# A two-layer graph network kernel: head-by-head products, late sums ahead of scores, zeroing on Scalar, source constants in PSUM

**Trace summary.** How to read it: one execution, slowest core, us unless ns; L and a number is a source line. 1 busy time by engine, 2 the same in 40 slices (tenths; PEclk the granted TensorE clock), 3 DMA queues, 4 the chain that set the end, 5 groups by cost and what they waited for, 6 DMA issues and landing times.

```text
span 1723.8 us, 28369 instructions
## 1 busy us (share of the span) xinstructions
PE 1339.5 (78%) x8020; PEld 821.6 (48%) x8020; DVE 1223.2 (71%) x2844; ACT 660.5 (38%) x1707; POOL 1223.3 (71%) x1277
## 2 busy tenths in 40 slices
PE   4267788888888888653898887888878888788886
PEld 2123332323333333332566665666656666566665
DVE  7578898787899798765776666566665656566663
ACT  3478776877511112222432223232233322333221
POOL 3377777777777677752777777777777777777774
PEclk8677799878989899755899999899989999999998
DMA  3333333333333233321332223322233222332231
GB/s 108 76 72 75 75 76 75 74 74 75 76 72 79 67 77 79 76 64 27 83 80 75 72 74 83 78 75 73 73 83 78 74 72 75 83 78 73 72 77 46
DMA packets 144216, 128.17 MB, mean 74 GB/s; under 512 B 54323, under 2 KB 122675, under 8 KB 144052
## 3 DMA queue, kind: packets, MB, share of 16 engines
q0 software_dynamic: 40192, 86.90, 20.7%
q1 hardware_dynamic: 103428, 39.31, 8.7%
q10 hardware_dynamic: 432, 0.07, 0.0%
HBM read 120.92 MB, written 5.22 MB: 73 GB/s over the span
## 4 chain that ended last, share of the span: by engine, by line
POOL 40%; issue 15%; DVE 9%; PE 4%; SPq 2%; DMA 1%; DVEq 1%; ACT 1%; POOLq 0%; ACTq 0%
POOL work L661 40%; DVE big L1150 5%; PE ps L1635 1%; SPq L540 1%; DVE big L1121 1%; SPq L538 1%; PE ps L1595 1%; DVEq L1113 1%; DMA w_sb<-vtab 1%; SPq L536 0%; PE ps L1623 0%; DVE work L1106 0%; PE ps L1584 0%; PE ps L1602 0%; ACT ohT L746 0%
## 5 line engine op out<-in xcount | busy, mean ns | idle before, releaser
L661 POOL DMA_INDIRECT work<-table,src_i x706 | 685.5, 971 | 258.8 <-issue 214.8
L652 POOL DMA_INDIRECT work<-table,src_i x550 | 522.0, 949 | 218.5 <-issue 165.6
L1752 PE MATMUL ps<-keep,work 128*128 128x384 bf16 x2525 | 455.9, 332 | 2.0 <-DVE work L1387 1.3
L1765 PE MATMUL ps<-work 128*128 128x128 f32 x1616 | 241.8, 313 | 144.2 <-DMA work<-table,src_i 136.3
L1752 PEld LDWEIGHTS ps<-keep,work 128*128 128x128 bf16 x2525 | 252.6, 103 | 149.5 <-issue 8.9
L1635 PE MATMUL ps<-big 128*17 128x512 f32 x800 | 279.9, 672 | 52.5 <-DVE big L1150 47.9
L1765 PEld LDWEIGHTS ps<-work 128*128 128x128 f32 x1616 | 226.9, 223 | 170.7 <-issue 166.4
L1150 DVE SCALAR_TENSOR_TENSOR big<-ps,big 128x512 f32<-128x512 f32 x400 | 273.3, 742 | 2.8 <-PE ps L1623 1.6
L1408 DVE TENSOR_TENSOR big<-big,ps 128x128 f32 x404 | 116.4, 288 | 199.8 <-PE ps L1765 158.4
L898 ACT ACTIVATE ohT<-typ_f,row_f 128x128 f32<-128x128 int32 x202 | 70.0, 394 | 395.9 <-PE ps L1740 379.2
L1387 DVE TENSOR_TENSOR work<-selfs,proj 128x640 bf16<-128x640 int16 x250 | 117.0, 488 | 53.6 <-PE ps L1752 46.5
(11 more groups left out here) (187 smaller groups left out, 1465.8 us busy)
## 6 DMA issues: line engine op xcount, KB each, us to landing
work<-table,src_i POOLq DMA_INDIRECT x1256
typ_f<-typ_r SPq DMA_DIRECT2D x202, 64.0 KB
dstb<-dst_r SPq DMA_DIRECT2D x138, 64.0 KB
w_sb<-vtab SPq DMA_DIRECT2D x552, 1.0 KB
dstb<-src_r SPq DMA_DIRECT2D x101, 64.0 KB
table<-big SPq DMA_DIRECT2D x5, 360.0 KB, 3.8
out<-work SPq DMA_DIRECT2D x25, 64.0 KB
table<-keep SPq DMA_DIRECT2D x23, 64.0 KB
```

Of the source, the lines that this page charges most:

```text
L652: nc.gpsimd.indirect_dma_start(out=g0[:, gi % SL, t, :], out_offset=None, in_=table0, in_offset=bass.IndirectOffsetOnAxis(ap=src_i[:, tile ...
L661: nc.gpsimd.indirect_dma_start(out=g1[:, s, t, :], out_offset=None, in_=table1, in_offset=bass.IndirectOffsetOnAxis(ap=src_i[:, gi * G + t ...
L1752: last = mm(cols((6 + s % 2) * 512, 3 * D), ohx[:, c % OHS, j, :], split[:, b].rearrange("p k c -> p (k c)"), start=(b == 0), stop=(b == N ...
L1765: last = mm(cols((2 + s % 2) * 512 + t // S1 * B * W1, B * W1), g1[:, s, t, :], sel1[:, s % 2, t].rearrange("p b w -> p (b w)"), start=(t ...
```

**Starting point.**

| | us |
|---|---|
| time, median of 3 (lowest, highest) | 1722.64 (1716.88, 1723.73) |
| the profiled execution's own time | 1725.64 |
| its span | 1723.8 |
| PE busy | 1339.5 (78%) |
| DVE busy | 1223.2 (71%) |
| ACT busy | 660.5 (38%) |
| POOL busy | 1223.3 (71%) |
| first layer's indirect DMAs, first to last start | 67.5 to 762.4 |
| products on Vector, first to last start | 199.7 to 706.2 |
| second layer's indirect DMAs, first to last start | 807.4 to 1706.7 |

**Task.**

```python
def layer0(x, edge_index, W, att_src, att_dst, bias):          # H, C = 8, 16
    h = (x @ W).reshape(n, H, C)
    e = leaky_relu(a_src[src] + a_dst[dst], 0.2)
    ex = exp(e - segment_max(e, dst)[dst])
    alpha = ex / segment_sum(ex, dst)[dst]
    return segment_sum(h[src] * alpha[:, :, None], dst).reshape(n, H * C) + bias
...
def layer1(h, src, dst, etype, norm, weight, w_comp, loop_weight, h_bias):   # 32 types, 8 bases
    W_rel = einsum('rb,bdf->rdf', w_comp, weight)
    agg = segment_sum(h[src] * norm, etype * n_nodes + dst)
    node_repr = einsum('rnd,rdf->nf', agg.reshape(R, n_nodes, d), W_rel)
    return relu(node_repr + h_bias + h @ loop_weight)
...
    x = x + layer0(relu(layernorm(x)), ...)
    x = x + layer1(relu(layernorm(x)), ...)
    return x
```

**Change tried.**

- A pass of products now has one head, not three or two: 16 passes of 25 products, in place of six. The spread values alternate between two PSUM banks, and those of the next pass are made at the tenth product of a pass.
- The bank that this frees holds the sums of the node blocks.
- In the turns without products, TensorE runs the sums of the turn before and of the node block ahead of the next turn's scores. In the others it runs them where it did.
- Eight of the memsets move from Vector to Scalar, as an activation with scale 0.
- The comparison constants of the second layer are copied once to PSUM, as float32, and line 1387 reads them there. The coefficients of the second layer move from bank 1 to bank 5.

```diff
@@ -43,8 +43,10 @@
 DW = 512
 NW = 2
 DB = NW * DW // P
-PASSES = [(w, heads) for w in range(NW) for heads in ((0, 1, 2), (3, 4, 5), (6, 7))]
-PRODUCTS = [(n, b, j, h) for n, (w, heads) in enumerate(PASSES) for b in range(NB) for j, h in enumerate(heads)]
+
+PASSES = [(w, h) for w in range(NW) for h in range(H)]
+PRODUCTS = [(n, b) for n in range(len(PASSES)) for b in range(NB)]
+SPREAD_AT = 9
 NPROD = len(PRODUCTS)
 RING = 8
 LOS = 4
@@ -79,18 +81,6 @@
 
 
 TURNS = schedule()
-
-
-def last_of_pass(n):
-    return max(k for k, product in enumerate(PRODUCTS) if product[0] == n)
-
-
-def spread_free(n, j):
-
-    return max((k + 1 for k, product in enumerate(PRODUCTS) if product[0] < n and product[2] == j), default=0)
-
-
-SPREADS = [(n, j) for n, (w, heads) in enumerate(PASSES) for j in range(len(heads))]
 
 
 def parts(t):
@@ -409,6 +399,7 @@
         s_hi = sem("s_hi")
         s_left = sem("s_left")
         s_mid = sem("s_mid")
+        s_bp = sem("s_bp")
         s_low = sem("s_low")
         s_xo = sem("s_xo")
         s_xm = sem("s_xm")
@@ -437,6 +428,8 @@
 
 
         ade = bank(0, G * H)
+
+        block_p = bank(0, CW).rearrange("p (b e) -> p b e", b=CB)
         pt = bank(0, G * H, G * H).rearrange("p (t h) -> p t h", t=G)
         PART = 512 + 128
 
@@ -451,16 +444,14 @@
             return 6 if g < WINDOW_READY and g % 2 else 7
 
 
-        EARLY = sum(1 for t in START if t <= DENSE_END)
-
         def sums_at(p):
-            return 5 * 512 if p < EARLY else (2 + (p % 2 if p < IN_LOOP else p - IN_LOOP)) * 512
+            return (4 if p < IN_LOOP else 2 + p - IN_LOOP) * 512
 
         def h1_at(p):
-            return 5 * 512 if p < EARLY else 4 * 512 if p < NB - 1 else 6 * 512
+            return (5, 4, 6)[max(0, p - IN_LOOP + 1)] * 512
 
         def hl_at(p):
-            return 5 * 512 if p < NB - 1 else 7 * 512
+            return (5 if p < NB - 1 else 7) * 512
 
         def pairs(eng, step):
 
@@ -490,6 +481,14 @@
 
         def gathered0(gi):
             return (gi // SL + 1) * 16 * G - (16 * (G - S_LAST) if gi == NS - 1 else 0)
+
+
+        DONE = LATE[0] - 1
+        CLEARED = {DENSE_END + 1: (0, NP), DENSE_END + 2: (NP, 2 * NP), DENSE_END + 3: (RINGAT, RHSAT),
+                   DENSE_END + 4: (RHSAT, DSOAT), NS - 5: (DSOAT, MISC), NS - 4: (HWAT, HWAT + DONE * ROW0),
+                   NS - 3: (AGG, AGG - AGG_LO + DONE * P), NS - 2: (PLANE, PLANE + DONE * P)}
+        LAST_CLEARED = ((AGG - AGG_LO + DONE * P, PLANE), (PLANE + DONE * P, HWAT), (HWAT + DONE * ROW0, RINGAT),
+                        (MISC, B * NP))
 
         CONST_DMAS = 8
         EDGE_DMAS = 7
@@ -775,16 +774,21 @@
                 nc.scalar.activation(rhs[:, g % 2], rhs[:, g % 2], ACT.Relu, scale=-1.0, bias=1.0).then_inc(s_rha, 1)
 
             def dense_sums(k):
-                n = PRODUCTS[k][0]
-                w, heads = PASSES[n]
-                if k == last_of_pass(n):
+                n, b = PRODUCTS[k]
+                if b == NB - 1:
+                    w, h = PASSES[n]
+                    rows = slice(32 * (h % 4), 32 * (h % 4) + 32)
                     act.wait_ge(s_dn, k + 1)
-                    for half in range(2):
-                        rows = [32 * (h % 4) for h in heads if h // 4 == half]
-                        if rows:
-                            last = nc.scalar.copy(dso[rows[0]:rows[-1] + 32, half, w * DW:w * DW + DW],
-                                                  bank(6, DW)[rows[0]:rows[-1] + 32])
-                    last.then_inc(s_ev, 1)
+                    nc.scalar.copy(dso[rows, h // 4, w * DW:w * DW + DW], bank(6, DW)[rows]).then_inc(s_ev, 1)
+
+            def clear(t):
+
+                act.wait_ge(s_dn, NPROD)
+                act.wait_ge(s_vm, 5 * sum(1 for start in START if start <= t))
+                act.wait_ge(s_a0, 4 * t)
+                lo, hi = CLEARED[t]
+                nc.scalar.activation(big[:, lo:hi], ones[:, 0:1].to_broadcast([P, hi - lo]), ACT.Copy,
+                                     scale=0.0).then_inc(s_zero, 1)
 
             def root_b(p):
                 root(p + NC + 1, slice(0, 1))
@@ -855,6 +859,8 @@
                             high_of = g + 1
                     if t in START:
                         root_b(START.index(t))
+                    if t in CLEARED:
+                        clear(t)
                 part_sums(NS - 1)
             with act.If(general > 0):
                 with act.Fori(0, T) as t:
@@ -1139,15 +1145,15 @@
                                         op=ALU.add).then_inc(s_cad, 1)
 
             def product(k):
-                n, b, j, h = PRODUCTS[k]
-                w = PASSES[n][0]
+                n, b = PRODUCTS[k]
+                w, h = PASSES[n]
                 if b == 0:
-                    dve.wait_ge(s_vl, SPREADS.index((n, j)) + 1)
+                    dve.wait_ge(s_vl, n + 1)
                 if k % (NPROD // NW) == 0:
                     dve.wait_ge(s_cad, CG if w else WINDOW_READY)
                 if k >= RING:
                     dve.wait_ge(s_dn, k - RING + 1)
-                nc.vector.scalar_tensor_tensor(out=ring[:, k % RING, :], in0=bank(2 + j, DW),
+                nc.vector.scalar_tensor_tensor(out=ring[:, k % RING, :], in0=bank(2 + n % 2, DW),
                                                scalar=hw[:, b, ROWF + h:ROWF + h + 1],
                                                in1=cnt[:, b, w * DW:w * DW + DW], op0=ALU.max,
                                                op1=ALU.mult).then_inc(s_pp, 1)
@@ -1186,17 +1192,6 @@
                 nc.vector.tensor_tensor(
                     out=oh1[:], in0=oh1[:], in1=wgt[:, gi * G:gi * G + G].unsqueeze(2).to_broadcast([P, G, W1]),
                     op=ALU.mult).then_inc(s_v1, 1)
-
-
-            DONE = LATE[0] - 1
-            CLEARED = {DENSE_END + 1: (0, NP), DENSE_END + 2: (NP, 2 * NP), DENSE_END + 3: (RINGAT, RHSAT),
-                       DENSE_END + 4: (RHSAT, DSOAT), NS - 5: (DSOAT, MISC), NS - 4: (HWAT, HWAT + DONE * ROW0),
-                       NS - 3: (AGG, AGG - AGG_LO + DONE * P), NS - 2: (PLANE, PLANE + DONE * P)}
-            LAST_CLEARED = ((AGG - AGG_LO + DONE * P, PLANE), (PLANE + DONE * P, HWAT), (HWAT + DONE * ROW0, RINGAT),
-                            (MISC, B * NP))
-
-            def clear(lo, hi):
-                nc.vector.memset(big[:, lo:hi], 0.0).then_inc(s_zero, 1)
 
             def late_outputs():
 
@@ -1291,13 +1286,12 @@
                                 add0(t - 1)
                             if t in START:
                                 output_b(START.index(t))
-                    if t in CLEARED:
-                        clear(*CLEARED[t])
                 add0(NS - 1)
                 late_outputs()
                 places1(0)
+                nc.vector.tensor_copy(block_p, block_at).then_inc(s_bp, 1)
                 for lo, hi in LAST_CLEARED:
-                    clear(lo, hi)
+                    nc.vector.memset(big[:, lo:hi], 0.0).then_inc(s_zero, 1)
                 nc.vector.memset(mark[:, 0:1], 0.0).then_inc(s_l0, 1)
                 dve.wait_ge(s_zero, len(CLEARED) + len(LAST_CLEARED))
             with dve.If(general > 0):
@@ -1371,7 +1365,7 @@
                 dve.wait_ge(s_v1, gi * 2 + 2)
                 nc.vector.tensor_tensor(
                     out=sel1[:, s], in0=oh1[:].unsqueeze(2).to_broadcast([P, G, B, W1]),
-                    in1=bank(1, G * B).rearrange("p (t b) -> p t b", t=G).unsqueeze(3).to_broadcast([P, G, B, W1]),
+                    in1=bank(5, G * B).rearrange("p (t b) -> p t b", t=G).unsqueeze(3).to_broadcast([P, G, B, W1]),
                     op=ALU.mult).then_inc(s_sel, 1)
 
             def picks(gi, s, chunks):
@@ -1386,7 +1380,7 @@
                         dve.wait_ge(s_xm, gi * NC - NC + c + OHS + 1)
                     nc.vector.tensor_tensor(out=ohx[:, c % OHS],
                                             in0=srcx[s % 2][:, c, :].unsqueeze(1).to_broadcast([P, CB, P]),
-                                            in1=block_at, op=ALU.is_equal).then_inc(s_xo, 1)
+                                            in1=block_p, op=ALU.is_equal).then_inc(s_xo, 1)
 
             def picked(gi, s):
 
@@ -1490,6 +1484,7 @@
                 split_low(3)
                 split_low(4)
                 dve.wait_ge(s_low, NC)
+                dve.wait_ge(s_bp, 1)
                 picks(0, 0, range(NC))
                 select1(0, 0)
                 picked(0, 0)
@@ -1616,22 +1611,23 @@
                               stop=(j == S0 - 1))
                 last.then_inc(s_cm, 1)
 
-            def spread_values(n, j):
-                w, heads = PASSES[n]
-                if spread_free(n, j):
-                    pe.wait_ge(s_pp, spread_free(n, j))
-                mm(cols((2 + j) * 512, DW), ident[0:H, heads[j]:heads[j] + 1].to_broadcast([H, P]),
+            def spread_values(n):
+                w, h = PASSES[n]
+                if n > 1:
```

(44 more changed lines are left out.)

**Outcome.** The kernel now needs 1.8% more time.

| | before | after |
|---|---|---|
| time, median (lowest, highest), us | 1722.39 (1716.88, 1723.73), 4 runs | 1753.06 (1747.91, 1757.64), 4 runs |
| ratio, 95% interval | | 1.0185 [1.0158, 1.0212] |
| span of the profiled execution | 1723.8 | 1752.1 |
| first product on Vector starts | 199.7 | 199.7 |
| last product on Vector starts | 706.2 | 751.1 |

The kernel is slower by 1.6 to 2.1%. The starts cut the profiled executions into stages. The products last 44.9 us longer (551.4 for 506.5), the turns from the last product to the second layer 1.1 us less (100.1 for 101.2), and the 706 DMAs of the second layer 16.7 us less (882.6 for 899.3). 44.9 - 1.1 - 16.7 = 27.1, of the 28.3 by which the span grew.

A forecast was written before the change was run, and what follows sets the result against it. GpSimd's indirect DMAs were taken to bound the kernel outside the products, and Vector or PE could within them. 60 us lost less 18 and 15 gained made about 28 us slower: 1751 us, range 1692 to 1800.

The forecast's parts named there:

- the main cause: In the products, same-head products share one column group; each was estimated to occupy PE 0.85 to 0.95 us, above Vector's 0.742.
- 60 - 18 - 15: Whole kernel: 60 us lost in the products, 18 and 15 us gained after them, about 28 us slower.
- The size of that cost: Products stretch: 507 us become 550 to 580 with waits, counted as 60 us.
- the buffers of GpSimd: During the products, GpSimd's ring of four groups would take up some of the added time; no separate size given.
- All else on PE: In the products stretch, the rest of PE's work beside the products was put at at least 150 us.
- The step that failed: Turns after the products: without memsets and waiting sums on Vector, 15 to 20 of GpSimd's 44 idle us come back.
- The constants in PSUM: Second layer: line 1387 slows to perhaps 0.8 us, indirect DMAs fall from 971 towards 940 ns, gaining 15 to 20 us.
- The rival that was named: Products: same-head products cost PE no more, both gains stand, about 1685 us; faster by over 0.5% was given 0.28.

**Why the prediction came out near, with one step that failed.**

The prediction was 1751 us in 1692 to 1800; 1753.06 was measured. The direction and the main cause were right. The sum, 60 - 18 - 15, was that near by luck, because two misses cancelled: the products cost 15 us less than said, and a gain of 18 us hardly came (1 us).

**The main cause: products of one head queue behind one another in one column group of TensorE.** The prediction read this from two stretches of the timeline before, three products of different heads in 1.21 us and one alone in 1.03. After, three of the same head take 2.75 us, 0.86 us each, within the 0.85 to 0.95 that was estimated. Where three instructions ran side by side (six starts within 0.62 us), one now follows another at 0.43 us. With the change kept whole and only the column groups of the matmuls spread over three (a kernel that leaves out part of each head's sum, with the same number of matmuls), the kernel took 1703.35 us, a ratio of 0.9922 to the kernel before in place of 1.0185, and the products lasted 501.9 us for 551.4. With head-by-head products put alone into the kernel before, it took 1773.65 us against 1718.33. That the column groups matter and not the addresses in PSUM, one stretch of the kernel before shows: six instructions that write all column groups, in three different banks, take 2.84 us. Over three groups the six of the products are 2.3 times as fast as in one (1.21 us for 2.75).

**The size of that cost: 60 us said, 45 measured.** Said was that the 507 us of products become 550 to 580; they became 551.4, the low end, and the 60 us that were counted lie at the middle, although the buffers of GpSimd were to take up some of it. The products kept PE busy for 371 us, within the 340 to 380 said. All else on PE came to 136 us (506.5 - 370.7), where at least 150 was said, and PE was idle for 45. TensorE's granted clock was higher too. From 200 to 700 us it was 0.97 after, with PE busy for 459 of the 500 us, and 0.89 before, with PE busy for 423. The other four kernels fall in line: 0.97 where the products of a head share a group, 0.90 and 0.91 where they do not. That may have paid part of the 15 us; no run separated it.

**The step that failed: 15 to 20 us back in the turns after the products, because Vector loses its memsets and its sums no longer wait.** That stage took 101.2 us before and 100.1 after, and GpSimd's idle time before the second layer, of which 15 to 20 of 44 us were to come back, became 47.6 us. Vector was not alone in setting those turns: before, in the profiled run, the chain of waits went through SyncE's issue of the destination loads (lines 536 to 540) and their landing, and no memset but one stood among its longest items. In two other traces of the same code (the kernel before with head-by-head products alone, and with the constants in PSUM alone) the chain went through Vector's memsets for 17.0 and 19.6% instead, at 101.2 and 100.2 us. The first chain is that of the kernel before, from 706 to 808 us; the second is that with the constants in PSUM, from 700 to 800 us, where line 1202 is the memset:

```profile
by line: SPq L540 18.3%; SPq L538 10.9%; issue 10.9%; DMA w_sb<-vtab 10.4%; SPq L536 7.2%; ACT ohT L746 3.4%; DMA table<-keep 3.3%; PE ps L1595 3.3%; DVE work L1106 2.5%; PE ps L1602 2.4%; ACT ohT L750 2.0%; PE ps L1658 2.0%; PE ps L1584 2.
```

```profile
by line: DVE big L1202 19.6%; issue 16.6%; DVE work L1109 10.4%; PE ps L1589 7.8%; PE ps L1607 5.3%; DVE big L1124 4.9%; PE ps L1659 3.2%; PE ps L1663 3.2%; PE ps L1608 3.2%; PE ps L1600 3.1%; PE ps L1664 2.6%; DVE stats L954 2.3%; DVE work
```

That reads as two chains of nearly equal length side by side, so that shortening one could give little; it is inferred from these chains, and no run shortened the loads. The zeroing moved to Scalar also made a new wait: it is issued ahead of the copy that PE's sums need, and 13 us of the chain after are Scalar zeroing. With the zeroing back on Vector and the early sums kept, the stage took 95.3 us, by one trace. The issue of the loads stood in the trace of the kernel before, and the prediction put it at nothing without a reason.

**The constants in PSUM: 15 to 20 us said, 16.7 measured.** The comparison went from 0.485 to 0.814 us (about 0.8 was said), 505 * 0.329 = 166 us more of Vector's work, and it fitted into idle time: the second layer was no slower for it. The mean indirect DMA went from 971 to 947 ns, 706 * 0.024 = 17 us. Alone, in the kernel before, this part gave 1703.03 us, a ratio of 0.9923. The prediction had each DMA fall, but the median stayed at 944 or 945 ns. Before, 133 of 706 took more than 1 us, 129 of them while a comparison ran; after, 19 did. So the comparison with two SBUF inputs lengthens some of the DMAs that run beside it (the mean of all 706 is 971 ns with it, 947 with one input in PSUM); through which resource is not shown.

**The rival that was named**, that same-head products cost PE no more because Vector set their pace anyway, with 1685 us, is refuted: Vector's 0.742 us is below the 0.86 us that one column group needs. With the column groups spread, the new order of passes did cost nothing, and the kernel ran at 1703.35 us. That is not the 1685 us of the rival either: it is what the constants in PSUM give by themselves (1703.03 us), so early spread values, early sums and zeroing on Scalar together brought nothing that these runs can tell from zero.

**What to carry to other kernels.**

When small-output matmuls are reordered, look at which column group each one writes: here six in three different groups took 1.21 us together and six in one group 2.75. Then compare what each output takes in the queue with what the engine that feeds it needs (here 0.86 against 0.74 us, and the products lasted 44.9 us longer). A slower instruction on an engine with idle time can be a gain if it disturbs the engine that sets the pace less (here 0.814 us for 0.485, at a ratio of 0.9923). Before work is moved off a chain, look for a second chain of about the same length, and at what the moved work will stand in front of on the engine that takes it.

**What the runs showed of the hardware that was not expected.**

- The interference on GpSimd's indirect DMAs is mild here: 24 ns of 971 on average, with 505 comparisons of 0.49 us beside 706 DMAs. It falls on a minority: 133 of 706 took more than 1 us (1.08 on average), and 129 of these overlapped a comparison that reads two SBUF tensors. Yet it is 17 us of the kernel, since those DMAs set the pace of the second layer.
- A product's float32 matmul of 17 columns and 512 elements stands in the traces as two instructions (800 for 400 products). In one column group, after, their weight loads start 0.43 us apart (505.41, 505.84, 506.27 and 506.70 us). Over three groups, before, six take 1.21 us together (from 552.97 us) at 0.59 to 0.60 us each, so all six start within 0.62 us. With only the column groups of the kernel after changed, six take 1.04 and 1.21 us in place of 2.75.
- Two profiled executions differ by 6.8 us in a stage with the same code (551.4 and 558.2 us of products), though the medians of the whole kernel agree within 5 us.
- Scalar zeroes 4096 float32 per partition in 3.60 us and Vector, before, in 3.47 us; for 2048 they took 1.90 and 1.77 us. So the move cost little in busy time, and its place in the order was what mattered.
